# Graph convolution, attention and routed experts on one core: the projection as a pipeline over pairs of tiles, and the experts' up weights staged by DMA

## The chip, the cores and the metric

One core of a Trainium2 chip runs the whole kernel. The metric is the device time of one execution in microseconds (us). Three runs of the kernel before took 912.27, 913.34 and 913.63 us; the median is 913.34.

Engines are named as the profile names them: PE (TensorE, matrix products), PEld (its weight loads), DVE (VectorE), ACT (ScalarE), POOL (GpSimd), SP (SyncE, which issues most of the DMA transfers). A name with q (PEq, PEldq, SPq) is the engine's sequencer.

## The reference

The input is x (2048 tokens of 256 features) and a sparse 2048 x 2048 adjacency matrix of integers.

```python
x = x + relu(ln(x) @ w_self.T + s[:, None] * sum(w_neigh, axis=1)[None, :])   # s = (adj @ ln(x)[:, 0]) where a row of adj has an entry
y = ln(x)                                             # q = y @ Wq + bq, and so for k and v: 8 heads of 32
o = softmax(q @ k.T / sqrt(32)) @ v                   # 2048 x 2048 scores per head
t = layernorm(y + o @ Wo + bo) * ln1_g + ln1_b
probs = softmax(t @ gate_W + gate_b)                  # 8 experts; idx = argmax, gw = max
out = (gelu(t @ W1[idx] + b1[idx]) @ W2[idx] + b2[idx]) * gw
x = x + out
```

Here ln is the layer norm without gain and bias. W1 is 8 x 256 x 1024, W2 is 8 x 1024 x 256. Everything is float32; the kernel does the large products of attention and experts in float16 with a high and a low part of each operand.

## The kernel before

Four stages run one after another: projection (`phase_project`, to about 149 us), attention (`phase_attend`, to about 700 us), routing (`phase_route`), experts (`phase_experts`, from about 742 us). Every engine has its own list of instructions, written out by hand in program order. Nothing schedules them; engines meet at semaphores only.

**Projection.** 16 tiles of 128 tokens, four groups of four. Groups 0 and 1 are written out, 2 and 3 are a hardware loop whose semaphore targets are worked out in registers. For each tile, VectorE normalises x into `xn_b` (line 285), multiplies the tile's 128 rows of the adjacency matrix with the normalised feature 0 of all tokens and sums each row (`s_col`, line 288), and ScalarE sums the same rows to see whether there is an entry (`r_col`, line 407). PE transposes `xn_b` (line 344), ScalarE copies the transposed tile out of PSUM (`xnt_b`, line 412), and PE forms the own term with `ws_t` (line 351). VectorE joins both into `z_b` (line 298) and the new x (line 306), takes its statistics (lines 309 to 313); GpSimd raises the variance to the power -0.5 (line 224), and VectorE normalises again (`xn2_b`, line 275). That is done for tile j-1 while tile j's row sum runs. `second(j-1)` transposes the result, ScalarE copies it twice (lines 426, 430), PE multiplies with `wv` (line 371) and ScalarE copies the values out (line 434).

Queries and keys are made once per group, from 512 columns at a time: four chunks (two of queries, two of keys), one beside each tile of the next group (line 381). ScalarE evicts a chunk twice, as float32 and float16 (lines 443, 444), one tile after PE has made it; GpSimd subtracts the two for the low part (line 232); SP stores both (line 184). Adjacency tiles (1 MB each) go into four buffers.

**Experts.** Tokens are sorted by expert into 23 slots of 128. For a slot s, GpSimd gathers the rows of its tokens, five slots ahead (line 1156), PE transposes them (line 1182), ScalarE and VectorE make a high and a low half (`th`, line 1238, `tl`, line 1260). PE multiplies with the up weights: 48 products of 128 columns, in two halves (line 1187); then ScalarE applies gelu, VectorE splits the result (lines 1275, 1277), and two slots later PE multiplies with the down weights: 24 products of 256 columns (line 1193). Both sets of weights lie in SBUF for all eight experts. Which expert a slot has is known only at run time, so PE's sequencer reads the number from a register and works out addresses with register operations between the matmuls. PE's order in a slot is: first half of up(s), transposes of s+1, first half of down(s-2), second half of up(s), second half of down(s-2). VectorE's `output(s-2)` writes the result, after which GpSimd scatters it (line 1162) and only then gathers the next tokens.

## Time and profile before

| | |
|---|---|
| runs, us | 912.27, 913.34, 913.63 |
| profiled execution, us | 913.21 |
| its span, first to last instruction, us | 911.5 |
| mean granted TensorE clock | 0.924 |
| PE busy | 777.4 us (85%) |
| VectorE busy | 581.2 us (64%) |
| ScalarE busy | 477.8 us (52%) |
| GpSimd busy | 498.2 us (55%) |

The span in 40 equal slices of 22.8 us, from the profile's page; each digit is the busy share (or granted clock) in tenths, 9 is 90% or more:

```profile
PE   2577774899999999999999999999757738999996
...
DVE  4769852877777777777777776777115744555553
ACT  1457561266666676766666766666720204333331
...
PEclk9769796599999999999999999999977759999998
```

The first six to seven digits are the projection. PE is busy there in two thirds of the time and its clock is below full; from slice 8 to 28 (attention) PE is full. Routing follows with a gap, then the experts with PE full again. PE's busy time is longer than its work at peak, as matmuls overlap each other; what a stage is worth is read from the distance between starts.

### The profile page before, as it was taken

What the parts mean: (1) busy time and instruction counts of PE and PEld (TensorE: products, weight loads), DVE (VectorE), ACT (ScalarE), POOL (GpSimd) and SP (SyncE); (2) the same over time, 40 slices, a digit from 0 to 9 for tenths busy, and PEclk for the clock granted to TensorE, in tenths of its full rate; (3) what the DMA queues carried; (4) which work ended last, traced back from release to release, by engine and by line L of the source; (5) the groups of instructions that cost most, each with busy time, mean ns of one, the idle gap of its engine ahead of it and who ended that gap; (6) DMA issues with size and microseconds to landing.
All of it is one profiled execution on the core that took longest, in us unless ns stands there. A gap on an engine that the chain in (4) does not pass through costs nothing. (4 is left out here: it accounts for less than half of the span.)

```text
span 911.5 us, 15260 instructions
## 1 busy us (share of the span) xinstructions
PE 777.4 (85%) x5019; PEld 334.5 (37%) x5019; DVE 581.2 (64%) x954; ACT 477.8 (52%) x970; POOL 498.2 (55%) x307
## 2 busy tenths in 40 slices
PE   2577774899999999999999999999757738999996
PEld 1344441122222222222222222222115627888885
DVE  4769852877777777777777776777115744555553
ACT  1457561266666676766666766666720204333331
POOL 1013224187878787887878787878845220333331
PEclk9769796599999999999999999999977759999998
DMA  9448623121121211121212121111126220121210
GB/s 334 167 138 274 214 83 100 35 68 39 43 67 36 75 33 60 49 61 32 79 31 71 39 61 48 53 41 34 45 65 189 76 59 15 49 71 55 66 46 13
DMA packets 53847, 70.97 MB, mean 78 GB/s; under 512 B 11020, under 2 KB 46800, under 8 KB 51600
## 3 DMA queue, kind: packets, MB, share of 16 engines
q1 hardware_dynamic: 50832, 61.88, 21.7%
q0 software_dynamic: 2944, 8.14, 3.1%
q8 instruction: 44, 0.72, 0.3%
q14 instruction: 27, 0.22, 0.1%
HBM read 55.24 MB, written 15.61 MB: 78 GB/s over the span
## 5 line engine op out<-in xcount | busy, mean ns | idle before, releaser
L717 ACT ACTIVATE p_ring<-ps_e 128x512 f32<-128x512 f32 x512 | 285.4, 600 | 187.3 <-PE ps_e L671 185.1
L734 DVE TENSOR_REDUCE max_part<-ps_m 128x1 f32<-128x1024 f32 x256 | 308.9, 1219 | 116.5 <-PE ps_m L610 115.5
L587 POOL TENSOR_TENSOR pair_sum<-p_ring 128x1024 f32<-128x1024 f32 x128 | 298.7, 2352 | 113.9 <-PE ps_d L641 94.2
L671 PE MATMUL ps_e<-q_st,k_st 98*128 98x512 f16 x512 | 197.7, 388 | 22.2 <-ACT p_ring L717 15.1
L610 PE MATMUL ps_m<-k_st,q_st 96*128 96x512 f16 x512 | 200.3, 399 | 14.9 <-DMA q_st<-qh_scratch 12.5
L671 PEld LDWEIGHTS ps_e<-q_st,k_st 98*128 98x128 f16 x512 | 48.9, 96 | 252.1 <-ACT p_ring L717 165.9
L628 PE MATMUL ps_o<-p_ring,v_all 128*32 128x512 f32 x1024 | 136.6, 605 | 1.0 <-ACT p_ring L717 1.0
L1248 ACT ACTIVATE hid<-ps_h,b_b 128x128 f32<-128x128 f32 x184 | 52.5, 369 | 86.6 <-DVE b_b L1266 52.5
L1162 POOL DMA_INDIRECT out<-out_b,to_row x23 | 25.2, 1097 | 108.5 <-DVE out_b L1290 106.8
L641 PE MATMUL ps_d<-pair_sum,ones_b 128*32 128x512 f32 x512 | 67.4, 598 | 2.3 <-POOL pair_sum L587 2.3
L610 PEld LDWEIGHTS ps_m<-k_st,q_st 96*128 96x128 f16 x512 | 49.9, 100 | 45.1 <-DVE max_part L734 13.7
L1187 PE MATMUL ps_h<-th,w1h 128*128 128x128 f16 x368 | 60.7, 229 | 5.2 <-DVE tl L1260 3.3
L1187 PE MATMUL ps_h<-th,w1l 128*128 128x128 f16 x368 | 53.5, 224 | 0.0
L1187 PE MATMUL ps_h<-tl,w1h 128*128 128x128 f16 x368 | 52.0, 224 | 0.0
L1193 PE MATMUL ps_y<-w2l,hid_h 128*128 x184 | 50.1, 272 | 0.0
L1193 PE MATMUL ps_y<-w2h,hid_l 128*128 x184 | 50.1, 272 | 0.0
L1193 PE MATMUL ps_y<-w2h,hid_h 128*128 x184 | 50.1, 272 | 0.0
L758 DVE RECIPROCAL inv<-ps_d 128x128 f32<-128x128 f32 x32 | 30.0, 936 | 24.9 <-PE ps_d L650 24.9
L232 POOL TENSOR_TENSOR qk<-qk 128x512 f16<-128x512 f32 x16 | 18.6, 1163 | 44.3 <-ACT qk L444 44.3
L224 POOL TENSOR_TENSOR rs<-ve,minus_half 128x1 f32<-128x1 f32 x16 | 9.4, 589 | 58.7 <-DVE ve L313 58.7
L1275 DVE TENSOR_SCALAR hid_h<-hid 128x512 f16<-128x512 f32 x46 | 19.5, 423 | 34.4 <-ACT hid L1248 34.4
L1187 PEld LDWEIGHTS ps_h<-th,w1h 128*128 x368 | 34.6, 99 | 17.4 <-issue 7.4
(189 smaller groups left out, 1007.0 us busy)
## 6 DMA issues: line engine op xcount, KB each, us to landing
adj_b<-in_adj SPq DMA_DIRECT2D x16, 1024.0 KB, 7.7
stage<-in_W SPq DMA_DIRECT2D x32, 512.0 KB, 3.8
k_st<-kh_scratch SPq DMA_DIRECT2D x24, 128.0 KB, 2.6
q_st<-qh_scratch SPq DMA_DIRECT2D x96, 32.0 KB, 2.3
x_all<-in_x SPq DMA_DIRECT2D x4, 512.0 KB, 5.5
hx_scratch<-x_b SPq DMA_DIRECT2D x16, 128.0 KB, 3.9
xn_scratch<-xn_b SPq DMA_DIRECT2D x16, 128.0 KB, 1.7
qh_scratch<-qk SPq DMA_DIRECT2D x16, 128.0 KB, 2.3
```

The lines of the kernel that those rows point to most:

```text
L587: nc.gpsimd.tensor_tensor(pair_sum[:, g % 2, :, :], tiles[:, 0:2, :], tiles[:, 2:4, :], ALU.add).then_inc(pairs_added, 1)
L610: m = nc.tensor.matmul(ps_m[j // 2 % 2][:, j % 2, :], q_st[0:QW, c, (j // NG) * P:(j // NG + 1) * P], k_st[0:QW, head % 2, (j % NG) * GW:( ...
L628: m = nc.tensor.matmul(ps_o[i * HD:(i + 1) * HD, :], v_all[:, KG * g + i, u // NG, :], p_ring[:, n % RING, i, :], start=g == 0, stop=g == ...
L641: m = nc.tensor.matmul(ps_d[i * HD:(i + 1) * HD, :], ones[:, :], pair_sum[:, i // 2, i % 2, :], start=half == 0, stop=half == 1, skip_grou ...
L671: nc.tensor.matmul(ps_e[j % 2][:, :], k_st[0:QM, head % 2, j * P:(j + 1) * P], q_st[0:QM, c, :], start=True, stop=True).then_inc(scores_do ...
L717: nc.scalar.activation(p_ring[:, n % RING, j % KG, :], ps_e[j % 2][:, :], ACT.Exp, scale=SCALE / MS).then_inc(probs_ready, 1)
L734: nc.vector.tensor_reduce(max_part[:, i:i + 1], ps_m[i % 2][:, :, :].rearrange("p a k -> p (a k)"), AX.X, ALU.max).then_inc(pair_max, 1)
L758: nc.vector.reciprocal(inv[:, :], ps_s[:, P:2 * P]).then_inc(inv_ready, 1)
L1162: pool.indirect_dma_start(dr["out"], bass.IndirectOffsetOnAxis(ap=T["to_row"][:, s:s + 1], axis=0), out_b[:, s % 2, :], None, bounds_check ...
L1187: return nc.tensor.matmul(ps_h[f // HALF][:, (f % HALF) * P:(f % HALF + 1) * P], T[w][:, bass.ds(e, 1), kc, f * P:(f + 1) * P].rearrange(" ...
L1193: return nc.tensor.matmul(ps_y[s % 2][:, 0:D], hid16[x][:, s % KEPT, f * P:(f + 1) * P], T[w][:, bass.ds(e, 1), f, :].rearrange("p a d -> ...
L1248: last = nc.scalar.activation(hid[:, f, :], ps_h[half][:, (f % HALF) * P:(f % HALF + 1) * P], ACT.Gelu_apprx_tanh, bias=b1_b[:, s % 2, f:f ...
```

## The change

Three edits.

**Projection.** Written out for all 16 tiles, without the loop. Query/key chunks are made for pairs of tiles (256 columns) instead of groups of four: four chunks per pair, two in each step, lagging four steps (`chunks_at(t, 4)`). Adjacency has six buffers, `ps_t` two banks. Both normalisations move from VectorE to GpSimd (`normalise`, `second_norm`, the second one a pair at a time), the result is kept for all tiles (`xn2_all`), and the transposed second normalisation is copied once for a pair, 512 columns, instead of twice for each tile. ScalarE evicts a chunk once, as float32; GpSimd makes the float16 part (a cast) and subtracts. The new x is written over `x_all`; it and `xn2_all` are stored by groups. The diagonal matrix that spreads feature 0 is made in four pieces, each followed by its product.

**Attention.** PE's wait for `k_const` (a memset of two rows of the keys' tile) stands behind the first two units' maxima instead of before them.

**Experts.** SP copies the up weights of slot s (two transfers, 512 KB each, inside SBUF) into one of two buffers, once `up(s-2)` has ended; PE's up products read these at fixed addresses and wait for `w1_in`.

PE in the projection, before: the step of one tile in the second group (`ps_t<-ident` are transposes, `ps_g` the own term, `ps_v` values, `ps_q` a chunk).

```order
L344 MATMUL ps_t<-ident,xn_b 128x128 x2
L351 MATMUL ps_g<-ws_t,xnt_b 128x256 x2
L365 MATMUL ps_t<-ident,xn_b 128x128 x2
L371 MATMUL ps_v<-wv,xn2t_b 128x256 x2
L381 MATMUL ps_q<-xn_t,wk 128x512 x2
```

That row of five is the same for every tile from the fifth on. PE now, an odd step and an even one:

```order
L321 MATMUL ps_t<-ident,xn_b 128x128 x2
L340 MATMUL ps_y<-ident,xn_all 128x128 x4
L330 MATMUL ps_g<-ws_t,xnt_b 128x256 x2
L350 MATMUL ps_v<-wv,xn_t 128x256 x4
L361 MATMUL ps_q<-xn_t,wk 128x256 x2
L361 MATMUL ps_q<-xn_t,wq 128x256 x2
L321 MATMUL ps_t<-ident,xn_b 128x128 x2
L330 MATMUL ps_g<-ws_t,xnt_b 128x256 x2
L361 MATMUL ps_q<-xn_t,wk 128x256 x2
L361 MATMUL ps_q<-xn_t,wq 128x256 x2
```

The second transposes and the values stand in every other step, for two tiles at once. ScalarE in the same places, before (`junk_a` is the adjacency count, `xnt_b` the copy that the own term needs, `qk` a chunk's eviction):

```order
L407 ACTIVATE junk_a,r_col<-adj_b 128x2048
L412 ACTIVATE xnt_b<-ps_t 128x256
L443 ACTIVATE qk<-ps_q,bqk_s 128x512
L444 ACTIVATE qk<-ps_q,bqk_s 128x512
L426 ACTIVATE xn2t_b<-ps_t 128x256
L430 ACTIVATE xn_t<-ps_t 128x2x128
L434 ACTIVATE v_all<-ps_v 128x256
```

and now:

```order
L396 ACTIVATE junk_a,r_col<-adj_b 128x2048
L403 ACTIVATE xnt_b<-ps_t 128x256
L411 ACTIVATE xn_t<-ps_y 128x512
L416 ACTIVATE v_all<-ps_v 128x512
L425 ACTIVATE qk<-ps_q,kh_bs 128x256
L425 ACTIVATE qk<-ps_q,qh_bs 128x256
L396 ACTIVATE junk_a,r_col<-adj_b 128x2048
L403 ACTIVATE xnt_b<-ps_t 128x256
L425 ACTIVATE qk<-ps_q,kh_bs 128x256
L425 ACTIVATE qk<-ps_q,qh_bs 128x256
```

The chunk evictions stood behind `xnt_b` and before the values; they stand at the end of a step now, directly ahead of the next count. PE in the experts, between two down halves, before (ISA and REGISTER_ALU are the address arithmetic; the piece stands four times in each half):

```order
L1187 ISA
L1187 MATMUL ps_h<-th,w1h 128x128
L1187 ISA
L1187 MATMUL ps_h<-th,w1h 128x128
L1187 MATMUL ps_h<-tl,w1h 128x128 x2
L1187 REGISTER_ALU
L1187 MATMUL ps_h<-th,w1l 128x128
L1187 REGISTER_ALU
L1187 MATMUL ps_h<-th,w1l 128x128
```

and now, the same six products, with the first of the down products behind them:

```order
L1188 MATMUL ps_h<-th,w1h_b 128x128 x2
L1188 MATMUL ps_h<-tl,w1h_b 128x128 x2
L1188 MATMUL ps_h<-th,w1l_b 128x128 x2
L1194 ISA
L1194 MATMUL ps_y<-w2h,hid_h 128x256
L1194 MATMUL ps_y<-w2h,hid_l 128x256
L1194 REGISTER_ALU
L1194 MATMUL ps_y<-w2l,hid_h 128x256
```

The up products have no register operation between them any more; the down products keep theirs. The diff, cut to its core:

```diff
+    RING = 6
+    PAIRS, PW = NT // 2, 2 * P
+    CHUNKS = (("kh", 0), ("qh", 0), ("kh", 1), ("qh", 1))
+    NCH = len(CHUNKS)
+    KEPT = 4
...
+        def chunks_at(t, lag):
+
+            p, c = divmod(t - lag, 2)
+            return [(p, 2 * c), (p, 2 * c + 1)] if 0 <= p < PAIRS else []
...
+            def normalise(t):
+                if t >= 2:
+                    pool.wait_ge(xn_turned, t - 1)
+                nc.gpsimd.tensor_scalar(xn_b[:, t % 2, :], x_all[:, t, :], rstd[:, t:t + 1], nmr[:, t:t + 1],
+                                        ALU.mult, ALU.add).then_inc(xn_ready, 1)
+
+            def second_norm(p):
+                q = slice(2 * p, 2 * p + 2)
+                pool.wait_ge(var_ready, p + 1)
+                nc.gpsimd.tensor_tensor(rs2[:, q], ve2[:, q], T["minus_half"][:, q], ALU.pow).then_inc(rs_ready, 1)
...
+                nc.gpsimd.tensor_copy(qk16[:, n % KEPT, 0, :], qk32[:, n % KEPT, :]).then_inc(qk_hi, 1)
+                pool.wait_ge(qk_hi, n + 1)
+                nc.gpsimd.tensor_tensor(qk16[:, n % KEPT, 1, :], qk32[:, n % KEPT, :], qk16[:, n % KEPT, 0, :],
+                                        ALU.subtract).then_inc(qk_split, 1)
...
+            for t in range(NT + 4):
+                if t + 1 < NT:
+                    turn(t + 1)
+                if t % 2 and 3 <= t <= NT + 1:
+                    second((t - 3) // 2)
+                if t + 1 < NT:
+                    own(t + 1)
+                if t % 2 and 3 <= t <= NT + 1:
+                    values((t - 3) // 2)
+                for p, c in chunks_at(t, 4):
+                    queries_keys(p, c)
...
+            for t in range(NT + 4):
+                if t < NT:
+                    count(t)
+                if t + 1 < NT:
+                    keep_xn(t + 1)
+                if t % 2 and 3 <= t <= NT + 1:
+                    keep_xn2((t - 3) // 2)
+                    keep_values((t - 3) // 2)
+                for p, c in chunks_at(t, 4):
+                    keep_qk(p, c)
...
-            pe.wait_ge(k_const, 1)
             for j in range(NT):
                 piece_of_maxima(0, j)
             turn_maxima(0)
             for j in range(NT):
                 piece_of_maxima(1, j)
+            pe.wait_ge(k_const, 1)
...
+        @block.sync
+        def _(sp):
+            pack = None
+            for s in range(SLOTS):
+                pack, e = experts(sp, s, pack)
+                if s >= 2:
+                    sp.wait_ge(up_done, (s - 2) * 2 + 2)
+                for w in ("w1h", "w1l"):
+                    sp.dma_start(w1_b[w][:, s % 2, :, :],
+                                 T[w][:, bass.ds(e, 1), :, :].rearrange("p a c f -> p (a c) f")).then_inc(w1_in[s % 2], 16)
...
-                                        T[w][:, bass.ds(e, 1), kc, f * P:(f + 1) * P].rearrange("p a f -> p (a f)"),
+                                        w1_b[w][:, s % 2, kc, f * P:(f + 1) * P],
...
+                            pe.wait_ge(w1_in[s % 2], 32 * (s // 2 + 1))
```

The first of the two step loops in it is PE's, the second ScalarE's.

## Rows read from the trace of the kernel before

**Rows 1.** Windows, projection: PE, PEld, DVE, ACT, POOL busy (instructions); clock, DMA share, GB/s

```profile
25.00:149.00 124.00, 86.30 (x256) 48.98 (x256) 84.19 (x176) 70.66 (x129) 28.04 (x32) 0.83 0.51 170
```

**Rows 2.** Timeline, one tile: start, us, engine, line, op out<-in, count [idle <-releaser]

```profile
87.86 1.13 PE L371 MATMUL ps_v<-wv,xn2t_b 128*128 128x256 f32 x4 [0.47 <-ACT xn2t_b L426]
...
88.82 1.88 PE L381 MATMUL ps_q<-xn_t,wq 128*128 x4
...
89.40 1.90 ACT L407 ACTIVATE junk_a<-adj_b 128x2048 f32<-128x2048 int32 x1
...
91.29 0.37 ACT L412 ACTIVATE xnt_b<-ps_t 128x256 f32<-128x256 f32 x1
...
91.56 0.69 ACT L443 ACTIVATE qk<-ps_q,bqk_s 128x512 f32<-128x512 f32 x1
...
91.72 1.13 PE L351 MATMUL ps_g<-ws_t,xnt_b 128*128 128x256 f32 x4 [0.80 <-ACT xnt_b L412]
```

**Rows 3.** Line 288, VectorE: count, ns min/median/max, first and last start

```profile
L288 DVE CUSTOM_DVE_ANT_0 junk_v<-adj_b,xn x16: 2281/2283/2287, 25.3 to 124.7; 128x2048 f32<-128x2048 int32 x16
```

**Rows 4.** Timeline, VectorE: diagonal; z_b to the next row sum

```profile
16.04 2.29 DVE L261 TENSOR_TENSOR junk_v<-ident,col 128x2048 f32<-128x2048 f32 x1
...
34.29 0.48 DVE L298 SCALAR_TENSOR_TENSOR z_b<-wn_bc,sg_col,ps_g 128x256 f32<-128x256 f32 x1 [0.61 <-PE ps_g L351]
...
36.11 0.40 DVE L285 TENSOR_SCALAR xn_b<-x_all,rstd,nmr 128x256 f32<-128x256 f32 x1
...
36.43 2.28 DVE L288 CUSTOM_DVE_ANT_0 junk_v<-adj_b,xn 128x2048 f32<-128x2048 int32 x1
```

**Rows 5.** Timeline, last own-term product and the next stage's first load

```profile
126.75 1.13 PE L351 MATMUL ps_g<-ws_t,xnt_b 128*128 128x256 f32 x4 [0.79 <-ACT xnt_b L412]
...
149.32 1.28 SPq L524 DMA_DIRECT2D k_st<-kh_scratch  x3
```

**Rows 6.** Timeline, PE, one expert slot

```profile
802.87 0.41 PE L1182 MATMUL ps_t<-ident,tok 128*128 128x128 f32 x2
...
804.43 0.28 PE L1187 MATMUL ps_h<-th,w1h 128*128 128x128 f16 x2
...
804.76 0.28 PE L1187 MATMUL ps_h<-th,w1h 128*128 128x128 f16 x2
...
807.30 0.35 PE L1187 MATMUL ps_h<-th,w1h 128*128 128x128 f16 x2
...
807.82 0.35 PE L1187 MATMUL ps_h<-th,w1h 128*128 128x128 f16 x2
...
809.29 0.41 PE L1182 MATMUL ps_t<-ident,tok 128*128 128x128 f32 x2
```

**Rows 7.** Line 1187: register operations in PE's sequencer, ns min/median/max

```profile
L1187 PEldq FUSED_REGOPS  x368: 46/46/175, 748.6 to 896.0; - x184
...
L1187 PEldq ALU_OP  x368: 32/32/36, 748.9 to 896.4; - x184
```

**Rows 8.** Lines 295 (VectorE) and 232 (GpSimd), ns min/median/max

```profile
L295 DVE SCALAR_TENSOR_TENSOR sg_col<-r_col,s_col x16: 147/156/1127, 27.6 to 127.4; 128x1 f32<-128x1 f32 x16
...
L232 POOL TENSOR_TENSOR qk<-qk x16: 1151/1156/1282, 63.4 to 145.3; 128x512 f16<-128x512 f32 x16
```

**Rows 9.** Windows, PE alone: us, busy (instructions), clock, DMA share, GB/s

```profile
30.00:60.00 30.00, 20.02 (x49) 0.56 0.58 203
...
92.00:96.00 4.00, 3.28 (x11) 0.75 0.86 308
```

**Rows 10.** Timeline, same slot: the gather; the tokens' low half

```profile
810.82 0.97 POOL L1156 DMA_INDIRECT tok<-hx_scratch,from_row  x1 [0.30 <-issue]
...
811.99 0.42 DVE L1260 SCALAR_TENSOR_TENSOR tl<-ps_t,th 128x256 f16<-128x256 f32 x1
```

**Rows 11.** Landing of adjacency loads (line 192), then of token gathers (line 1156)

```profile
DMA to landing us min/median/max: 4.7/5.7/8.0
...
DMA to landing us min/median/max: 3.3/3.5/4.7
```

More of the change, by code:

```diff
@@ L317, in _ @@
[L317 to L319 removed]
+            dve.wait_ge(x_rstd, 1)
+            nc.vector.tensor_tensor(col0[:, :], x_all[:, :, 0], mean[:, :], ALU.subtract).then_inc(chain, 1)
+            link.n += 1
+            nc.vector.scalar_tensor_tensor(nmr[:, :], mean[:, :], -1.0, rstd[:, :], ALU.mult, ALU.mult).then_inc(x_scaled, 1)
+            dve.wait_ge(chain, link.base + link.n)
+            link(nc.vector.tensor_tensor(col0[:, :], col0[:, :], rstd[:, :], ALU.mult))
@@ L321, in _ @@
+            for t in range(NT + 1):
+                if t < NT:
+                    sum_row(t)
+                if t:
+                    finish(t - 1)
         @block.tensor
@@ new lines, in own, with second @@
+            def own(t):
+                pe.wait_ge(xnt_ready, t + 1)
+                if t >= 2:
+                    pe.wait_ge(z_done, t - 1)
+                for kc in range(KC):
+                    last = nc.tensor.matmul(ps_g[t % 2][:, 0:D], xnt_b[:, t % 2, kc, :], ws_t[:, kc, :],
+                                            start=kc == 0, stop=kc == KC - 1)
+                last.then_inc(self_done, 1)
+            def second(p):
+                pe.wait_ge(xn2_ready, 2 * p + 2)
+                if p:
+                    pe.wait_ge(xn2t_kept, p)
+                for i in range(2):
+                    for kc in range(KC):
+                        last = nc.tensor.transpose(ps_y[:, (2 * i + kc) * P:(2 * i + kc + 1) * P],
+                                                   xn2_all[:, 2 * p + i, kc * P:(kc + 1) * P], ident[:, :])
+                last.then_inc(xn2_turned, 1)
@@ L350, in body, with values @@
+            def values(p):
+                pe.wait_ge(xn2t_kept, p + 1)
+                if p:
+                    pe.wait_ge(v_out, p)
+                for i in range(2):
                     for kc in range(KC):
-                        last = nc.tensor.matmul(ps_g[j % 2][:, 0:D], xnt_b[:, j % 2, kc, :], ws_t[:, kc, :],
+                        last = nc.tensor.matmul(ps_v[:, i * D:(i + 1) * D], xn2_t[:, p % 2, kc, i * P:(i + 1) * P], wv[:, kc, :],
                                                 start=kc == 0, stop=kc == KC - 1)
-                    last.then_inc(self_done, 1)
@@ L390, in _ @@
+            turn(0)
+            own(0)
+            for t in range(NT + 4):
[9 more added lines that the diff above has]
+                    queries_keys(p, c)
         @block.scalar
```

447 lines of the change are left out of this document (187 added, 260 removed).

## The prediction, written before the changed kernel was run

> **What bounds the kernel now.** First the stretches by engine. From 25 to 149 us the projection runs and no engine is full: TensorE (PE) is busy 86.3 of 124 us, VectorE 84.2, ScalarE 70.7, at a mean granted clock of 0.83 [rows 1]. So this stage is a chain of waits, and I read one tile in order of time. Values' matmuls end at 87.86 + 1.13 = 88.99; ScalarE copies them out, starts counting the next adjacency tile at 89.40 (1.90 us), copies the turned tile at 91.29, and at 91.72 PE may begin the next own-term product [rows 2]. ScalarE and PE work by turns. The sixteen row sums of VectorE start from 25.3 to 124.7 us, 99.4/15 = 6.63 us apart [rows 3]; one round of VectorE's own work would take about 4.5: 2.28 for the row sum, some 0.2 for the small one after it, then 2.14 from z_b to the next row sum, of which 0.32 is a normalisation [rows 3, 4]. The last own-term product is at 126.75 and the next stage's first transfer at 149.32 [rows 5].
>
> The attention stage (from there to about 700 us) isn't changed but for one wait. In the expert stage PE is the chain. From one pair of token transposes to the next is 809.29 - 802.87 = 6.42 us [rows 6], for 23 slots. The same six 128-column matmuls take 804.76 - 804.43 = 0.33 us where PE's sequencer is ahead of the array and 807.82 - 807.30 = 0.52 where it isn't [rows 6]. Between such six stand two register operations of 46 ns and two of 32, 156 ns in all [rows 7], and 0.33 + 0.16 = 0.49: the array waits for address arithmetic.
>
> **Projection: the steady loop.** Nothing in front of the end is saved by taking work from VectorE, since its 4.5 us are hidden under 6.6. What counts is the new order on PE and ScalarE. PE: turn(t+1), own(t+1), in odd steps values, then two query/key chunks of step t. ScalarE: count(t), keep_xn(t+1), then it evicts the chunks of the *same* step t. Before, ScalarE evicted the chunk that PE had made one tile earlier. Now count(t+1) stands behind an eviction that waits for PE's last product of step t, and own(t+2) waits for the copy behind count(t+1). The two engines alternate once a tile, with everything in the loop:
>
> - two products with 256 columns take 0.96 us (88.82 - 87.86 in rows 2; the second pair begins there). Even step: own 0.96 + two chunks 1.92 + 0.17 until the last ends (1.13 - 0.96) + 0.49 for hand-over and eviction (0.41 from 88.99 to 89.40 with a plain copy of the same size; half of the 512-column eviction's 0.69 is 0.35, so a little more) + 1.89 counting (89.40 to 91.29) + 0.43 from the copy's start to PE (91.29 to 91.72) = 5.86 us.
> - Odd step: the values of two tiles are four products more, 1.92, so 7.78 us. Mean 6.8 us, against 6.2 for a tile before at the high clock (6.6 on average).
>
> The chunks cost PE a little more than before (1.92 a tile against 1.88 for the two 512-column products now); the ring of six adjacency buffers buys nothing here, since in no step above does an engine wait for adjacency data.
>
> **Projection: start and end.** Row sum 0 starts at 25.3 now. The diagonal, 2.29 us in one piece [rows 4], is made in four, so PE's broadcasts could begin 1.7 us earlier; with the neighbour weights' reduction now ahead of it I take 1.6, and the normalisation (0.32) leaves VectorE: about 23.4, a gain of 1.9. Tiles 0 to 2 are then paced by VectorE, since own(4) waits for z of tile 2: 23.4 + 4 row sums of 2.3 + 2 finishes of 2.2 + 0.7 = 37.7. Then own(5) at 43.6 (no chunks yet: own 0.96, values 1.92, 0.3, copy 0.5, 1.89, 0.43), and own(15) after five even and five odd steps: 43.6 + 5 x 5.86 + 5 x 7.78 = 111.8, where it was at 126.75. Much of this lead is lost at the end, as the pipeline is four to five steps deep: count(15) ends 5.3 us later at 117.1, pair 6's values and four chunks bring PE to 123.4, the last pair's norms come from GpSimd by about 124, transposes, copy and values to 127.7, three pairs of chunks from there 5.8 = 133.5 with eviction 134.3, cast and subtraction of two chunks 2 us, stores 3.2: about 140. That is 28 us behind own(15), where 22.6 were.
>
> Two costs come on top. GpSimd now does 7 operations a tile. The subtraction of 512 columns takes 1.16 us there [rows 8], so 256 take about 0.6, and if all the others cost as much, with the power once in two tiles: 3 to 4 us a tile, inside 6.8. While it runs, VectorE can stall: the sg_col operation takes 147 ns at least and 1127 at most [rows 8], the long ones beside a GpSimd subtraction. Three VectorE operations a tile are of this kind; at most 0.6 us each, 1.8 us on 4.5, still under 6.8; only the first tiles feel it. I take 1.5 us, bounds 0 and 4. The page "SBUF — State Buffer" of the Trainium skill (Who interferes with whom) says that a VectorE instruction with two SBUF inputs and a GpSimd instruction that reads SBUF exclude each other for the whole length of either. By that rule, which speaks against this change, the row sum would shut GpSimd out too, and 2.28 + 0.42 + 0.15 + 3 to 4 = 6 to 7 us a tile would be serial, at the upper end 0.2 us over the loop, 2 us in 12 tiles. The row on sg_col agrees with the rule; for the row sum itself no row here shows an overlap.
>
> The clock is the larger. Between 30 and 60 us it was granted at 0.56, with PE busy 20 of 30 us, and at 92 to 96 it was 0.75 [rows 9]: this stage hovers between the two levels (1.2 and 2.4 GHz). The new loop leaves PE idle for about 2.3 us in one piece per tile where the old one had several gaps under 1 us. With all PE work at the low level the even step is 8.7 us and the odd 12.6, 10.7 against 6.8, so each us at the low level loses about a third. The old stage spent 34% of its time there (1 - 0.83 doubled). I take the same share, some 37 us: 12 us. Bounds: 10 us at the low level (3 us lost) and 75 (25). The end is 140 + 1.5 + 12 = 153.5 against 149.3: **+4 us**, bounds -6 and +17.
>
> The wait for k_const moved behind the first maxima: nothing. These wait for the key and query loads too, which are issued from 149.32 on [rows 5]; if the memset was the later of the two, a fraction of a us is gained.
>
> **Experts.** The 48 up matmuls of a slot lose their register operations; eight groups of six save 0.16, but two or three of these were hidden by the sequencer's lead after the down matmuls. A slot at the array's pace: up 8 x 0.334 = 2.67, down halves 2 x 1.31 = 2.62 and transposes 0.25 (802.87 to 804.43 is 1.56 for both, rows 6; a down half is twelve matmuls of 109 ns): 5.54, so at most 0.88 us saved. Three other chains then come due.
>
> - VectorE: from the slot's start at 807.30 to the low half of the next tokens at 811.99 + 0.42, and about 0.3 to PE, is 5.4 us [rows 6, 10]. Just under 5.54: no cost, 0.1 if any.
> - The up weights: 1 MB per slot in two transfers, issued when up(s-2) ends, due when up(s) starts, 2 x 5.54 - 4.5 = 6.6 us later. 1 MB of adjacency alone landed in 4.7 us at best, 5.7 median, 8.0 at most [rows 11], + 0.4 for the second issue. Hidden at the median; at 8.0 the slot would be (8.4 + 4.5)/2 = 6.45 and all gain gone. No row shows a large copy inside SBUF.
> - The gathers: the gather is issued at 810.82, 3.52 us into a slot [rows 10], and its tokens are turned in the next slot after the first up half. That is 6.42 + 1.99 - 3.52 = 4.9 us now. With a shorter slot it is 5.54 + 1.34 - 3.52 = 3.36, and the gather lands in 3.3 to 4.7, median 3.5 [rows 11]. **This is the new wait.** A stall x lengthens slot and slack both: x = (landing + 0.1 - 3.36)/2. At 3.5 it is 0.12. But the weight loads are issued 4.5 us into the slot, while the gather is under way until 7: I take 4.2 for the landing, x = 0.47, slot 6.0. The page "DMA: Bandwidth & Descriptors" (Issuing engines are not separate DMA queues) of the Trainium skill says that transfers of all engines run on the same 16 DMA engines and interleave; by it the two share. No row before shows them together.
>
> Saved 0.45 us in each of 21 slots (the first runs at the low clock): -9.5. Start of the stage: 2 MB of weights beside the first gather, +1. So **-8.5 to -9**; bounds -18 (landing 3.5) and 0.
>
> **Sum**, against the profiled execution's 913.2 us (span 911.5; the runs' median is 913.34, so the difference is nothing): 913.2 + 4.2 - 9 = 908.4, said as 908.
>
> **Rivals.**
> 1. The projection keeps its clock: PE has 4.8 us in one piece in odd steps, which speaks for it; the old stage's 34% against. End at 143, -6: 913.2 - 6 - 9 = 898.
> 2. The gather isn't delayed by the weight loads: its landing varies little now, 3.3 to 4.7 [rows 11]; against it, nothing as large as the weights moves beside it. Slot 5.66, 21 x 0.8 = 17 saved: 913.2 + 4 - 17 + 1 = 901.
> 3. Other side, slower: the alternation of PE and ScalarE pulls the clock down for most of the stage. One mechanism: 2.3 us idle in each step, low clock, longer steps. With 65 us at the low level the loss is 22, the end at 163, +14: 913.2 + 14 - 9 = 918. It decides from 50 us at the low level.
> 4. Weight loads or gathers pace the experts at about today's slot (landing over 5 us for the gather or 8 for the weights): 913.2 + 4 + 0 = 917.
>
> **How the numbers follow.** Forecast 0.42 (its own range 903 to 913), rival 1 0.21, rival 2 0.13, rival 3 0.16, rival 4 0.08. About 0.2%, 1.8 us, is what measurements of this kernel can tell from no change: faster means below 911.5, slower above 915.2. The forecast is faster in three of four of its cases, same in most of the rest; rivals 1 and 2 are faster, 3 and 4 slower: faster 0.62, same 0.14, slower 0.24. Range 895 to 922.
>
> **What would show it.** In the changed kernel's projection: own-term products alternately about 5.9 and 7.8 us apart at the high clock; ScalarE idle before the query/key eviction with PE as releaser, PE idle before the own product with ScalarE's xnt_b as releaser; next stage's first load near 153; mean clock near 0.8. In the experts: the six up matmuls 0.33 us apart throughout, PE's sequencer without register operations on that line, token transposes 6.0 us apart, and a wait of PE for the token gather of about half a microsecond in nearly every slot. I am wrong if PE never waits for the gather, if it waits for w1_in, or if the projection's steps are paced by VectorE or GpSimd.

## The result: about 9 us faster, forecast about 5

Five executions of the changed kernel took 900.99 to 904.09 us, median 903.5; five of the kernel before 909.72 to 913.63, median 912.27. The ratio is 0.9901, 95% interval 0.9878 to 0.9923: 9 us faster, with 7 to 11 as the interval. Measured again later, beside other kernels, it was 0.989 (0.9844 to 0.9935). The forecast was 908.0, a gain of 5 against 913.2. The direction was right and the time lies inside the range, but the gain is 1.7 to 2.1 times the forecast one (9.0 us, for 5.2 against the profiled 913.2 or 4.3 against the median of 912.27).

| | before | after |
|---|---|---|
| profiled execution, us | 913.21 | 900.99 |
| span, us | 911.5 | 899.2 |
| PE busy, us | 777.4 | 755.3 |
| VectorE busy | 581.2 | 562.8 |
| ScalarE busy | 477.8 | 466.5 |
| GpSimd busy | 498.2 | 545.3 |

The page of the changed kernel, 40 slices of 22.5 us:

```profile
PE   3566764899999999999999999999865854999996
...
DVE  4955621877777777677777777777314572555563
ACT  2454441266767666666667666666740113444432
...
PEclk9699987599999999999999999999986657999998
...
GB/s 339 279 191 229 67 84 139 36 54 55 34 78 32 80 32 62 50 50 43 53 59 34 79 32 68 43 61 29 46 10 149 134 48 231 215 245 248 251 233 26
```

In the projection (the first six to seven digits) ScalarE and VectorE are clearly less busy than they were, and the stage is no shorter for it. In six of the last seven slices the experts now move 215 to 251 GB/s: the staged up weights.

### Where the time is in the two traces

The projection by windows (us; busy time and instructions of PE, PEld, DVE, ACT, POOL; granted clock, DMA share, GB/s), which answers to [rows 1]:

```profile
25.00:149.00 124.00, 77.79 (x312) 62.20 (x312) 64.70 (x127) 56.97 (x95) 70.86 (x103) 0.87 0.50 161
```

The timeline, last own-term product and the next stage's first load, which answers to [rows 5]:

```profile
116.55 1.13 PE L330 MATMUL ps_g<-ws_t,xnt_b 128*128 128x256 f32 x4 [2.51 <-ACT xnt_b L403]
...
148.20 1.26 SPq L512 DMA_DIRECT2D k_st<-kh_scratch  x3
```

The last own-term product comes 10.2 us earlier than before (126.75), but from it to the end of the stage it is now 31.6 us against 22.6: 9.1 of the 10.2 are given back. One part of that is the deeper pipeline, the other the clock. The values of a pair of tiles, first in the loop and then the last two:

```profile
82.73 1.89 PE L350 MATMUL ps_v<-wv,xn_t 128*128 128x256 f32 x8
...
122.35 3.66 PE L350 MATMUL ps_v<-wv,xn_t 128*128 128x256 f32 x8 [2.50 <-ACT xn_t L411]
...
132.93 3.50 PE L350 MATMUL ps_v<-wv,xn_t 128*128 128x256 f32 x8 [0.69 <-ACT xn_t L411]
```

The same eight products took 1.8 and 1.6 us longer in the end, where the granted clock was 0.79 and 0.78 (120 to 124 and 124 to 128 us) and 0.57 (132 to 136). Without these 3.4 us the end would be about 28 us long, an estimate. In this pair of traces the stage ends 1.1 us earlier.

One step of the loop in the changed kernel, in order of time (start, us, engine, line, operation, idle before):

```profile
76.17 1.13 PE L330 MATMUL ps_g<-ws_t,xnt_b 128*128 128x256 f32 x4 [2.51 <-ACT xnt_b L403]
...
77.14 1.03 PE L361 MATMUL ps_q<-xn_t,wk 128*128 128x256 f32 x4
...
78.01 1.03 PE L361 MATMUL ps_q<-xn_t,wq 128*128 128x256 f32 x4
78.21 0.47 ACT L425 ACTIVATE qk<-ps_q,kh_bs 128x256 f32<-128x256 f32 x1 [2.08 <-PE ps_q L361]
...
79.07 0.47 ACT L425 ACTIVATE qk<-ps_q,qh_bs 128x256 f32<-128x256 f32 x1 [0.39 <-PE ps_q L361]
...
79.44 1.90 ACT L396 ACTIVATE junk_a<-adj_b 128x2048 f32<-128x2048 int32 x1
...
81.33 0.37 ACT L403 ACTIVATE xnt_b<-ps_t 128x256 f32<-128x256 f32 x1
...
81.76 1.13 PE L330 MATMUL ps_g<-ws_t,xnt_b 128*128 128x256 f32 x4 [2.07 <-ACT xnt_b L403]
...
89.07 1.13 PE L330 MATMUL ps_g<-ws_t,xnt_b 128*128 128x256 f32 x4 [2.51 <-ACT xnt_b L403]
```

This is the alternation that was forecast, row by row: PE makes the two chunks, ScalarE waits 2.08 us for them, evicts, counts, copies; PE waits 2.07 to 2.51 us for the copy. The even step is 81.76 - 76.17 = 5.59 us, and the next, odd one ends at 89.07, 7.31 us later. The forecast was 5.86 and 7.78.

The experts: one slot of PE, and the ends of the stage:

```profile
744.13 1.23 POOL L1157 DMA_INDIRECT tok<-hx_scratch,from_row  x1 [21.33 <-POOLq L792]
...
751.14 0.37 PE L1188 MATMUL ps_h<-th,w1h_b 128*128 128x128 f16 x2 [1.46 <-DVE tl L1262]
...
798.25 0.44 PE L1183 MATMUL ps_t<-ident,tok 128*128 128x128 f32 x2
...
800.27 0.97 POOL L1157 DMA_INDIRECT tok<-hx_scratch,from_row  x1 [0.30 <-issue]
...
802.88 0.27 PE L1188 MATMUL ps_h<-th,w1h_b 128*128 128x128 f16 x2 [0.23 <-issue]
...
803.21 0.28 PE L1188 MATMUL ps_h<-th,w1h_b 128*128 128x128 f16 x2
...
803.54 0.28 PE L1188 MATMUL ps_h<-th,w1h_b 128*128 128x128 f16 x2
...
805.07 0.44 PE L1183 MATMUL ps_t<-ident,tok 128*128 128x128 f32 x2 [0.69 <-DMA tok<-hx_scratch,from_row]
...
810.64 0.39 PE L1183 MATMUL ps_t<-ident,tok 128*128 128x128 f32 x2
...
892.84 0.98 POOL L1163 DMA_INDIRECT out<-out_b,to_row  x1 [1.62 <-DMA out<-out_b,to_row]
```

Six up matmuls take 0.33 us (803.54 - 803.21) also where they took 0.52 [rows 6]. A single product takes what it took, 219 ns in the median (219 to 227 before); what is gone are the 736 register operations of that line [rows 7]. The transposes at 805.07 waited 0.69 us for a gather issued at 800.27; the next slot, without such a wait, is 810.64 - 805.07 = 5.57 us. From 769.48 to 876.01 there are 18 slots, 5.92 us each. The same 18 took from 770.13 to 887.05 in the kernel before, 6.50 each.

Stage by stage, from such starting times in the two traces:

| stretch | before | after | difference | forecast |
|---|---|---|---|---|
| start to next stage's first load | 149.3 | 148.2 | -1.1 | +4 |
| attention, to the first load of the routing | 528.5 | 528.0 | -0.5 | 0 |
| routing, to the first token gather | 65.4 | 67.9 | +2.6 | 0 |
| first gather to last scatter | 162.0 | 148.7 | -13.3 | -9 |

Read alone, this table says that both terms were off, and that something unchanged costs 2.6 us. The experiments say otherwise for two of these rows.

### The profile page after: what moved, and what is told of

Same layout as the page of the kernel before. It is cut to its first block and busy times, and to the rows that moved or that the text cites. A ratio compares the mean times of both kernels' runs of the same rounds, so it can differ in the third digit from the quotient of the medians.

```text
span 899.2 us, 14512 instructions
## 1 busy us (share of the span) xinstructions
PE 755.3 (84%) x5083; PEld 343.8 (38%) x5083; DVE 562.8 (63%) x909; ACT 466.5 (52%) x939; POOL 545.3 (61%) x379
## 5 line engine op out<-in xcount | busy, mean ns | idle before, releaser
L1188 PE MATMUL ps_h<-th,w1h_b 128*128 128x128 f16 x368 | 51.1, 221 | 6.1 <-DVE tl L1262 4.2
L1188 PE MATMUL ps_h<-th,w1l_b 128*128 128x128 f16 x368 | 51.2, 221 | 0.0
L1188 PE MATMUL ps_h<-tl,w1h_b 128*128 128x128 f16 x368 | 51.1, 221 | 0.0
L330 PE MATMUL ps_g<-ws_t,xnt_b 128*128 128x256 f32 x64 | 21.5, 467 | 30.9 <-ACT xnt_b L403 26.8
L207 POOL CAST qk<-qk 128x256 f16<-128x256 f32 x32 | 17.9, 559 | 39.0 <-ACT qk L425 39.0
L616 PEld LDWEIGHTS ps_o<-p_ring,v_all 128*32 128x32 f32 x1024 | 20.1, 108 | 54.1 <-ACT p_ring L705 27.6
L269 DVE CUSTOM_DVE_ANT_0 junk_v<-adj_b,xn 128x2048 f32<-128x2048 int32 x16 | 37.4, 2336 | 4.4 <-ACT xn L387 4.1
```

Of the source, the lines that this page charges most:

```text
L269: nc.vector.tensor_tensor_reduce(out=junk_v[:, :], in0=adj_b[:, t % RING, :], in1=xn0[:, :], scale=1.0, scalar=0.0, op0=ALU.mult, op1=ALU.add,
L616: m = nc.tensor.matmul(ps_o[i * HD:(i + 1) * HD, :], v_all[:, KG * g + i, u // NG, :], p_ring[:, n % RING, i, :], start=g == 0, stop=g == ...
L1188: return nc.tensor.matmul(ps_h[f // HALF][:, (f % HALF) * P:(f % HALF + 1) * P], w1_b[w][:, s % 2, kc, f * P:(f + 1) * P], x[:, s % 2, kc ...
```

## Experiments

All ratios are to the kernel before on the same chip, with 95% intervals.

### The two halves apart

**The experts' half alone** (the projection and the wait on k_const as before):

```diff
+        w1_b = {w: sb(w + "_b", [P, 2, KC, FF], F16) for w in ("w1h", "w1l")}
...
+                for w in ("w1h", "w1l"):
+                    sp.dma_start(w1_b[w][:, s % 2, :, :],
+                                 T[w][:, bass.ds(e, 1), :, :].rearrange("p a c f -> p (a c) f")).then_inc(w1_in[s % 2], 16)
```

> The kernel before with the experts' half of the change alone (up weights staged by two DMAs a slot); projection as before. From the two traces the stage from the first gather to the last scatter went from 162.0 to 148.7 us (-13.3), the routing ahead of it, whose code is unchanged, took 2.6 us more in that one execution. Theory A (the experts' half brought nearly the whole gain, the slot is 5.92 us against 6.50 and waits for the token gather): 10 to 13 us faster than before, ratio 0.986 to 0.989; first gather to last scatter 148 to 150. My prediction's number for this half was -8.5 to -9, ratio 0.990. Rival B (half of the gain came from the projection, and the experts' stage gains only about 4 to 6 once its start and the routing are counted): ratio 0.993 to 0.996. If the extra 2.6 us of routing belong to the experts' change, routing is again near 67.9; if it is run-to-run spread, it may be anywhere from 65 to 68.

Measured: 0.9848 (0.9814 to 0.9881), 899.9 us against 911.7: 14 us by the ratio (12 by the medians), 11 to 17 as the interval. GpSimd's first gather and last scatter in its trace:

```profile
744.41 1.24 POOL L1169 DMA_INDIRECT tok<-hx_scratch,from_row  x1 [21.39 <-issue]
...
893.86 0.98 POOL L1175 DMA_INDIRECT out<-out_b,to_row  x1 [1.62 <-DMA out<-out_b,to_row]
```

149.5 us from one to the other. This half alone brings at least the whole gain. The routing ahead of it took 70.2 us here, more than the 65 to 68 that I had allowed for.

**The projection's half alone**, twice: the whole new projection with this edit of the attention, and the experts' function as before:

```diff
-            pe.wait_ge(k_const, 1)
             for j in range(NT):
                 piece_of_maxima(0, j)
             turn_maxima(0)
             for j in range(NT):
                 piece_of_maxima(1, j)
+            pe.wait_ge(k_const, 1)
```

> The kernel before with the projection rewritten and the wait on k_const moved; the experts as before. Theory A (steps of 5.6 and 7.3 us and 32 us at the low clock, not 5.9, 7.8 and 37 as I had forecast; the stage ends 1.1 us earlier): 0 to 2 us faster than before, ratio 0.998 to 1.000. What my prediction said: +4 us, ratio 1.0045. Rival B (the projection brought half of the gain of 9, by a better state of the clock for what follows): 4 to 6 us faster, ratio 0.993 to 0.996.

> The projection's half of the change alone, a second time. The first gave 1.0026 with an interval from 1.0001 to 1.0052, while the first two traces of the whole change had this stage end 1.1 us earlier than before; since then old projections ended at 149.3 and 145.9 and new ones at 147.8 to 151.9, so one pair of traces does not tell them apart. If this half costs what I had forecast (4 us, or the 2.4 of the first measurement): ratio 1.000 to 1.005 again. If the stage is 1 us shorter: 0.997 to 1.000.

Measured: 1.0026 (1.0001 to 1.0052) and 1.0039 (1.0017 to 1.0060), with 12 runs against 17 each time: 2.4 and 3.6 us slower. Both intervals lie above 1. From the first trace, the next stage's first load, and the expert stage:

```profile
151.86 1.26 SPq L512 DMA_DIRECT2D k_st<-kh_scratch  x3
...
745.03 1.23 POOL L1144 DMA_INDIRECT tok<-hx_scratch,from_row  x1 [21.34 <-SPq L1105]
...
907.38 0.98 POOL L1150 DMA_INDIRECT out<-out_b,to_row  x1 [1.63 <-DMA out<-out_b,to_row]
```

So this half costs about 3 us; my theory A of 0 to 2 us gained, read off one pair of traces, was wrong. Two things explain it, and both go with the clock.

First, the end of the projection moves with the time at the low level (by windows of 4 us from 24 to 148 us). The old projection ended at 149.3 with 40 us there and at 145.9 with 29. The new one ended at 147.8 to 149.4 in five traces with 29 to 32 us, and at 151.9 and 152.0 in two with 37 and 38. Traces with a like share of low clock are 2.0 us (147.9 to 145.9) and 2.5 us (151.9 to 149.3) apart: the new stage is that much longer, and the -1.1 of the first pair came from comparing 32 us at the low level with 40.

Second, 1.3 us are lost in the attention. It took 529.75 us in both traces of this half and 528.0 to 528.5 in the other seven; its granted clock was 0.5 for the first 32 us in these two, for the first 28 or so in the others. Why is open.

The stretch from first gather to last scatter hardly spreads: 162.0, 162.4, 162.1 with the old experts; 148.7, 149.5, 149.2 with the new (150.5, 149.2 and 151.9 in the runs with a late eviction, below). The whole is then -13 + 3 to 4, which is the measured -9 to -10.

**The changed kernel again**, beside others:

> The changed kernel once more, on one chip with the other three and with the kernel before. Its halves measured alone gave 0.9848 (experts) and 1.0026 (projection), whose sum is -1.26%, or -11.4 us, against 0.9901 for the whole. If the halves simply add (theory A): ratio 0.986 to 0.991. If the halves work against each other (rival: the projection's new timing costs the experts' stage or the routing something): 0.990 to 0.993.

Measured: 0.989 (0.9844 to 0.9935). The halves add within their intervals.

### Routing, whose code nobody touched

In these nine traces (with those of the next section) the routing took from 63.4 to 70.2 us, and on the whole it was the shorter the later it began: it began between 674.3 and 681.6, but the first gather came always between 742.6 and 745.6. PE alone in its first 44 us (us, busy and instructions, granted clock, DMA share, GB/s), from the trace that began earliest (experts' half alone):

```profile
674.30:718.30 44.00, 33.92 (x112) 0.64 0.47 144
```

and the one that began latest (projection's half alone):

```profile
681.60:725.60 44.00, 31.33 (x142) 0.81 0.53 156
```

The early one had a clock of 0.64 and got through 112 instructions in the time in which the late one, at 0.81, did 142. Over all nine the time goes with this clock: 70.2 us at 0.64; 67.9, 67.7 and 67.7 at 0.66 to 0.70; 66.6 and 65.2 at 0.73; 65.4 at 0.77; 63.9 and 63.4 at 0.81. So the +2.6 us of the first comparison (0.66 for 0.77) goes with the granted clock, not with an instruction. Why the clock comes out so is open: the late eviction below began its routing at 654.8 and took 67.6 us, so it is no fixed point of time, and 21 us gained further ahead did arrive.

### The gather as the new wait

**One more token buffer**, so that each gather is issued a slot earlier (the first output term goes into the free columns of the token buffer, for space):

```diff
-    AHEAD, KEPT = 5, 3
+    AHEAD, KEPT = 6, 3
```

> The changed kernel with six token buffers in place of five, so that each gather is issued one slot earlier (the output's first term is written into the token buffer's free columns, which makes room for it). Theory A (in the changed kernel the slot waits for the token gather, 0.2 to 0.8 us in it): the wait for the gather is gone, the slot falls from 5.92 to 5.5 to 5.6, 21 slots save 7 to 8 us: 16 to 18 us faster than before, ratio 0.980 to 0.983. Rival C (VectorE's chain or the weight loads, which share the DMA engines, come due at once): the slot stays at 5.8 or more, at most 2.5 us are saved, ratio 0.987 to 0.990, and the trace shows PE waiting for tl or for w1_in instead.

Measured: 0.9821 (0.9790 to 0.9851), some 6 to 7 us faster than the changed kernel. Token transposes in its timeline:

```profile
780.01 0.39 PE L1183 MATMUL ps_t<-ident,tok 128*128 128x128 f32 x2
...
785.53 0.39 PE L1183 MATMUL ps_t<-ident,tok 128*128 128x128 f32 x2
...
791.06 0.39 PE L1183 MATMUL ps_t<-ident,tok 128*128 128x128 f32 x2
```

All that PE waited for on a DMA in 760 to 880 us (engine, line and tile, releaser: total us, times, longest us):

```profile
PEld ps_h L1188 <- DMA w1l_b<-w1l: 1.4, 5, 0.4
...
PE ps_h L1188 <- DMA w1l_b<-w1l: 0.2, 1, 0.2
```

Slots of 5.52 and 5.53 us follow each other; the wait for the gather is gone. The mean over the same 18 slots is 5.62, since a few are longer: the second weight load is late by up to 0.4 us five times. Theory A, with its 0.980 to 0.983; the weights come due next, but barely.

**The two indirect DMAs in the other order**, no extra buffer:

```diff
-                scatter(s)
                 if s + AHEAD < SLOTS:
                     gather(s + AHEAD)
+                scatter(s)
```

> The changed kernel with the two indirect DMAs of a slot in the other order on GpSimd: the next tokens' gather ahead of the scatter of the output, no sixth buffer. Both wait for the same event, so the gather is issued 1.4 us earlier (1.12 for the scatter and 0.30 behind it). Theory A (the gather's issue time is what the slot waits for; landings of 3.5 to 4.8 against 3.4 us of room become 3.5 to 4.8 against 4.8): nearly the whole gain of the sixth buffer, slot 5.5 to 5.6, ratio to before 0.980 to 0.984. Rival (the later scatter comes due for the output's two buffers, or shares the DMA engines with the gather and makes it land later): slot 5.7 or more, ratio 0.985 to 0.990.

Measured: 0.9820 (0.9791 to 0.9849), and 5.59 us a slot over the same 18. Another handle on the same wait with the same result: what counts is when the gather is issued. The scatter, now behind it, held up nothing.

**No weight loads** after the first two slots (the later slots use the up weights of these two experts, so the output is another):

```diff
                 if s >= 2:
-                    sp.wait_ge(up_done, (s - 2) * 2 + 2)
+                    continue
```

> The changed kernel with the up weights loaded only for the first two slots; later slots use these two experts' weights. Theory A (the 1 MB a slot of weight loads delays the token gather, from 3.5 to about 4.2 us, and the stall in the slot is half of what the landing exceeds 3.3): gathers land in 3.3 to 3.6 and the slot goes from 5.92 to 5.60 to 5.70, 5 to 7 us faster than the changed kernel, ratio to before 0.983 to 0.985. Rival (the gather lands late by itself, whatever runs beside it): slot 5.85 to 5.95, ratio as the changed kernel's. With the gather issued one slot earlier the slot was 5.55, so that is the floor.

Measured: 0.9885 (0.9834 to 0.9937), beside 0.989 for the changed kernel: no difference that this can tell. Its wait on the gather (same view, total us, times, longest us):

```profile
PEld ps_t L1183 <- DMA tok<-hx_scratch,from_row: 4.1, 8, 1.0
```

and the landing of its gathers, from the line that issues them:

```profile
DMA to landing us min/median/max: 3.3/3.6/7.6
```

The 7.6 belongs to the first five gathers, which run beside the loads that are kept. From the sixth on the landing is 3.3/3.5/4.3 here, 3.3/3.8/4.8 in the changed kernel and 3.3/3.4/4.7 in the kernel before.

The slot is 5.79 us, where it is 5.92 with the loads and 5.62 with an earlier gather. So by this one trace the weight loads explain 0.13 of the 0.30 us of stall, and 0.17 are there without them: a gather issued at 799.10 was used at 803.01 after a wait, 3.9 us later. The 0.13 is not much more than the spread, as six traces with the loads have slots of 5.92 to 6.02. My expectation (5.60 to 5.70) put all of the stall on the loads, and at least a part of that was wrong.

### The alternation of PE and ScalarE

**Evict one step later.** ScalarE evicts in step t the chunks that PE made in step t - 1; the two chunks of a step share a PSUM bank, steps alternate between two. First the bank, then PE's wait, then ScalarE's order:

```diff
+        def part_of(n):
+            return ps_q[n // 2 % 2][:, n % 2 * PW:(n % 2 + 1) * PW]
...
-                if n >= 2:
-                    pe.wait_ge(qk32_ready, n - 1)
+                if n >= 4:
+                    pe.wait_ge(qk32_ready, n // 2 * 2 - 2)
...
                     keep_xn2((t - 3) // 2)
-                    keep_values((t - 3) // 2)
-                for p, c in chunks_at(t, 4):
+                for p, c in chunks_at(t, 5):
                     keep_qk(p, c)
+                if t % 2 and 3 <= t <= NT + 1:
+                    keep_values((t - 3) // 2)
```

(GpSimd's split and SP's stores move a step too.)

> The changed kernel with ScalarE evicting the query/key products one step later than PE makes them (the two products of a step share a PSUM bank, steps alternate between two banks), so that the count of the next tile no longer stands behind PE's last product. Theory A (the alternation of PE and ScalarE sets the projection's step): the loop of both is broken, a pair of tiles takes 9.5 to 10.5 us in place of 12.9 at the high clock, five pairs save 12 to 17, one more stage of depth gives back 1: 11 to 16 us faster than the changed kernel, ratio to before 0.972 to 0.978. Rival D (the row sum of VectorE and GpSimd's operations exclude each other, 2.8 us of locked VectorE work and 3.3 us of GpSimd in each tile, so a pair cannot go under 12.2): at most 4 us saved, ratio 0.986 to 0.990, own-term products 6.1 us apart and every row sum or GpSimd operation waiting for the other. Rival E (the granted clock falls and takes the gain back): pairs of 9.5 to 10.5 at the high clock but most of the stage at 1.2 GHz, ratio 0.980 to 0.987.

> The late eviction alone once more, on one chip with the version that also has the cast moved, since the two (0.9665 and 0.962, intervals 0.003 to 0.005 to each side) were measured in different calls. If moving the cast brings 3 to 6 us (GpSimd, shut out by the row sum, paces a part of the steps): again 0.965 to 0.968. If it brings nothing: 0.961 to 0.964.

Measured: 0.9665 (0.9631 to 0.9699) and 0.9631 (0.9602 to 0.9659): 31 to 34 us faster than before, 22 to 24 faster than the changed kernel, more than the 11 to 16 expected. From the first trace, own-term products of PE and the next stage's first load:

```profile
50.56 1.13 PE L333 MATMUL ps_g<-ws_t,xnt_b 128*128 128x256 f32 x4
...
56.26 1.13 PE L333 MATMUL ps_g<-ws_t,xnt_b 128*128 128x256 f32 x4 [0.90 <-ACT xnt_b L406]
...
126.90 1.26 SPq L516 DMA_DIRECT2D k_st<-kh_scratch  x3
```

The odd step is 5.70, the even one from 56.26 to 59.81 is 3.55: 9.25 a pair where it was 12.9. Not all pairs are so good: from own(4) at 40.18 to own(15) at 101.89 it is 5.61 us a tile, where the changed kernel needed 7.05. The stage ends 21.3 us earlier; 14.7 of that is there at own(15), and 6.6 come from a shorter end (25.0 us for 31.6), which I had not expected to gain anything. Of the 6.6, 3.2 are the clock: the values of the last two pairs took 1.99 us each here, 3.66 and 3.50 in the changed kernel. The loop had a higher clock as well (6 us at the low level from 40 to 104 us, where the changed kernel had 14), so some of the 14.7 may be the clock too. The steps themselves were compared at the high level, and there PE waits 0.9 us for the copy where it waited 2.07 to 2.51. Theory A is shown: the order on ScalarE, not the work, set the pace. A pair of 9.25 rules out rival D's floor of 12.2, and 6 us of 64 at the low level rule out rival E.

What comes next is seen in the same trace. VectorE's row sum beside GpSimd in the timeline:

```profile
53.30 2.73 DVE L272 CUSTOM_DVE_ANT_0 junk_v<-adj_b,xn 128x2048 f32<-128x2048 int32 x1
...
53.84 2.75 POOL L199 TENSOR_TENSOR rs<-ve,minus_half 128x2 f32<-128x2 f32 x1
```

and from its waits, 45 to 105 us:

```profile
PEld ps_y L343 <- POOL xn_all L202: 7.8, 3, 3.7
```

A two-column power of GpSimd, 0.69 us when alone (at 75.36 in the changed kernel), starts inside a row sum and ends 0.6 after it. PE waited three times for GpSimd's second normalisation, up to 3.7 us. So rival D's mechanism exists, but it did not hold the pair at 12.2 us. In the loop of the changed kernel it was hidden. At its start it was not: the first two-column power, at 33.87, took 2.72 us beside the row sum below, and PE waited for the normalisation behind it.

```profile
33.74 2.29 DVE L269 CUSTOM_DVE_ANT_0 junk_v<-adj_b,xn 128x2048 f32<-128x2048 int32 x1
...
38.10 1.12 PE L340 MATMUL ps_y<-ident,xn_all 128*128 128x128 f32 x4 [3.24 <-POOL xn_all L199]
```

**With GpSimd's cast moved to ScalarE**, which writes the f16 part from PSUM:

```diff
-                nc.gpsimd.tensor_copy(qk16[:, n % KEPT, 0, :], qk32[:, n % KEPT, :]).then_inc(qk_hi, 1)
...
+                for dst in (qk32[:, n % KEPT, :], qk16[:, n % KEPT, 0, :]):
+                    last = nc.scalar.activation(dst, part_of(n), ACT.Identity, bias=b_col[name][:, part:part + 1], scale=QS)
```

> The late eviction with the f16 high part of queries and keys written by ScalarE straight from PSUM (as the kernel before did) in place of GpSimd's cast: GpSimd loses 4 casts of 0.40 us a pair of tiles, ScalarE gets 4 evictions of 0.47 a pair. Theory D (with the late eviction GpSimd, shut out by VectorE's row sum for 2.3 us of every 4.6, is what delays every second or third step): the own-term products come 5.0 to 5.3 us apart in place of 5.6, 3 to 6 us faster than the late eviction alone, ratio 0.960 to 0.963. Rival (ScalarE is as full by then: counts 3.8, copies 2.0, evictions 3.8 make 9.6 us a pair against VectorE's 9.2): no gain, ratio 0.966 to 0.970.

Measured: 0.9620 (0.9572 to 0.9668); late eviction alone 0.9665 and 0.9631. Own(4) to own(15) at 5.46 us a tile against 5.61. The gain, if any, is 1 to 4 us, and within the intervals; by this run it isn't shown. The repeated late eviction, 0.9631, fell into the range that I had written down for a cast whose move brings nothing (0.961 to 0.964).

### All together

> Both experiments that were faster together: ScalarE evicts the query/key products one step later, and the gather is issued one slot earlier. They touch different stages. Theory (they add): 0.9665 less 0.008, ratio 0.957 to 0.961, about 873 to 876 us. Rival (the granted clock or the routing stage takes part of it back): 0.962 to 0.967.

Measured: 0.9586 (0.9545 to 0.9628), 873.8 us. Late eviction and earlier gather add.

> All three edits together on the changed kernel: eviction one step later, high part written by ScalarE, gather one slot earlier. Late eviction with the cast on ScalarE gave 0.962, the gather 0.008 more than its base. Theory (they add): ratio 0.952 to 0.957, 866 to 871 us. Rival (the cast's move brought nothing and its 0.962 was spread): 0.957 to 0.961, as without it.

Measured, with the cast on ScalarE too: 0.9519 (0.9495 to 0.9544), 868.1 us median of 5 (867.0 to 870.7): 44 us under the kernel before and some 34 under the changed one, the best of this study. Against 0.9586 without the cast's move, on another chip, that is 6 us. So the runs don't agree on what moving the cast is worth; anything from nothing to 6 us is left open.

## Why the prediction was right or wrong, by its own steps

- **Projection, steady loop: the mechanism was right, the step 5% too long.** PE and ScalarE alternate with everything in the loop, as the rows at 76.17 to 89.07 show, and VectorE waits instead of pacing. Forecast 5.86 and 7.78, measured 5.59 and 7.31. I priced two 256-column products at 0.96; behind another product they start 0.87 apart (78.01 - 77.14). With five of each step it made 3.7 us. That this loop is what costs was shown by breaking it: 22 to 24 us.
- **Projection, the end: right but for the clock.** 28 us from own(15) forecast, 31.6 measured, of which 3.4 are the values at the low level. The forecast had the clock in a term of its own. One piece was late: the last pair's normalisation came at 131.5 and not by 124, as it stood in GpSimd's list behind casts that waited for ScalarE until 127.45, and PE waited 2.1 us for it.
- **Projection, the clock: 37 us at the low level forecast.** The seven traces with this projection have 29, 30, 31, 32, 32, 37 and 38 us, the two with the old one 40 and 29. So rivals 1 and 3, with 10 and 65 us, did not come about. The mean from 25 to 149 us was 0.87, not near 0.8.
- **Projection, the port stalls: 1.5 us, of about the right size but mostly of another kind.** They were to come from VectorE held up by GpSimd. What is seen in the first tiles is above all GpSimd held up by VectorE's row sum (the power of 2.72 us): own(4) began at 39.0 where 37.7 was forecast without such stalls.
- **Projection, sum: +4 forecast, +2.4 and +3.6 measured alone. The size was luck.** The end of the stage was forecast at 153.5; it came at 147.8 to 152.0. The difference is near only because the 149.3 that I started from was itself late, with 40 us at the low level; the other old trace has 145.9. And 1.3 us of the loss lie in the attention, where nothing was forecast.
- **k_const: nothing, right.** From the next stage's first load to its first product it is 4.0 us where it was 4.3.
- **Experts: this is the step that failed, in size.** -8.5 to -9 forecast, -13.3 in the stage and 11 to 17 in the time. The terms that were mis-sized are the saving of a slot and what lies outside the steady slots. Of the 4.8 us that were missed:
  - 2.3 lie in the 18 steady slots, which saved 0.58 us each where 0.45 was put. The slot before is 6.50 in the mean of 18, and I took 6.42 from one pair [rows 6]. The slot after is 5.92 in this trace, forecast 6.0; in other traces it is up to 6.02, so this part is within the spread. My own figures, 6.42 - 6.0, would have made 0.42 and not 0.45.
  - 1.6 lie in the three intervals ahead of these. They went from 18.8 to 15.8 us together, 1.0 each. No gather wait is in them, since the first five gathers are issued at the start; I had put the stall on them too.
  - 1.3 lie in the drain, from the last transposes to the last scatter (18.1 to 16.8), which I left out.
  - The first interval lost 0.2 (4.42 to 4.66) where I took nothing, and the start cost 1.1, as forecast.
- **The gather as the new wait: right in kind, too large in size.** PE waits for it in about every second slot, by up to 0.9 us, not in nearly every one. I put its landing at 4.2 us beside the weight loads; in the steady slots the median is 3.8, and with that my own formula gives (3.8 + 0.1 - 3.36)/2 = 0.27. Measured is a stall of 0.30, but on top of 5.62: the floor of 5.54 holds where nothing waits (5.52 to 5.57), and a few slots are longer. Moving the gather's issue, in two ways, brought 6 to 7 us. That the weight loads are what delays it is borne out in part: without them 0.17 of the 0.30 stay. Rival 2 (901, a landing of 3.5 us) fails by these 3.8 us, but the measured time lies between it and the forecast. The Trainium skill (DMA: Bandwidth & Descriptors, Issuing engines are not separate DMA queues) has the transfers of all engines interleave on the same 16 DMA engines; the landings agree with it, 3.8 us with the loads and 3.5 without in the steady slots, and 6.9 for 3.9 in the first five.
- **VectorE's chain and the weights: hidden in the steady slots, right.** The landing of the weights was 2.9 to 6.0 us. Once, in the first slot, PE's weight load waited 1.8 us for them. That wait for w1_in was named as a sign of being wrong; it came only there, beside a wait of 1.46 us for VectorE (751.14 above).

## What to carry to other kernels

Take a loop's period as the mean over many rounds, before and after, never from one pair of rows, and count every round, the first ones and the drain too: 0.13 us in each of 18 slots, three early rounds and a forgotten drain made 5 of the 13 us. When work is moved so that an engine evicts what was made in the same step, look for what stands behind that eviction in its queue; here one step of slack was worth more than twice the whole change. And two traces of a kernel whose clock wavers can't price a stage to 3 us: run the halves alone, and compare traces with a like share of the low clock.

## What was not expected of the hardware

- **VectorE's row sum shuts GpSimd out, also from small operations.** In the changed kernel, in order of time:

```profile
77.80 2.39 DVE L269 CUSTOM_DVE_ANT_0 junk_v<-adj_b,xn 128x2048 f32<-128x2048 int32 x1
...
78.75 1.69 POOL L207 CAST qk<-qk 128x256 f16<-128x256 f32 x1 [0.70 <-ACT qk L425]
...
81.14 0.40 POOL L207 CAST qk<-qk 128x256 f16<-128x256 f32 x1
```

The same cast takes 0.40 us alone and 1.69 when it starts inside the row sum, which ends at 80.19, 0.25 us ahead of it. The other way, a row sum that began while GpSimd subtracted took 2.73 for 2.29 us (53.30 above). The rule weighed in the prediction, that a VectorE operation with two SBUF inputs and a GpSimd operation that reads SBUF exclude each other for their whole length (the Trainium skill, SBUF — State Buffer, Who interferes with whom), agrees with these rows.

- **The first gathers land late beside the first weight loads.** The first five took 4.8, 6.9 and 7.5 us (least, median, most) in the changed kernel and 4.7, 7.0 and 7.6 where only the first two slots load weights, but 3.4, 3.9 and 4.7 in the kernel before. From the sixth on the medians are 3.8, 3.5 and 3.4.

- **An unchanged stage was longer or shorter together with its granted clock:** 63.4 to 70.2 us for the same routing, at 0.81 and 0.64. In nine traces that gave back part of what was gained in front of it, or made up what was lost. What sets the clock there is not shown.
